# One block for three stages, an earlier first FFN matrix, and fused links in the arctanh chains

**Profile.** One profiled execution on the slowest core, in us unless ns is written; L12 is line 12 of the kernel. 1 busy time (PEld: TensorE's weight loads), 2 busy tenths in 40 slices (PEclk: granted clock), 3 DMA queues, 4 the chain that ended last, 5 costly groups with the idle time before them and its releaser, 6 DMA issues. The chain is left out here.

```text
span 278.4 us, 5164 instructions; the slowest of 8 cores (273.5 to 278.4 us)
## 1 busy us (share of the span) xinstructions
PE 185.0 (66%) x1972; PEld 97.7 (35%) x1972; DVE 209.2 (75%) x355; ACT 159.8 (57%) x227; POOL 163.1 (59%) x311
## 2 busy tenths in 40 slices
PE   0002044575831999859986999639669967979871
PEld 0001023253521445534442655314334423444430
DVE  3899999299952247894678956899475779798983
ACT  2881322165856003996957859057813599787730
POOL 2588994177801058877666977278730686763600
PEclk9999999998655799997999999966979999999997
DMA  6993159910001007350004776100000000001011
GB/s 122 280 337 141 54 187 241 305 49 5 5 2 27 0 16 287 81 221 2 0 0 92 235 278 189 39 0 0 4 0 0 4 1 0 0 0 40 0 39 74
DMA packets 7511, 23.39 MB, mean 84 GB/s; under 512 B 1584, under 2 KB 1584, under 8 KB 6320
## 3 DMA queue, kind: packets, MB, share of 16 engines
q1 hardware_dynamic: 7488, 23.08, 26.4%
HBM read 19.67 MB, written 1.05 MB: 74 GB/s over the span
## 5 line engine op out<-in xcount | busy, mean ns | idle before, releaser
L877 PE MATMUL ps<-wi,xT 128*128 128x512 f32 x96 | 46.2, 634 | 0.0
L1728 PE MATMUL ps<-w,wi 128*128 128x512 f16 x128 | 29.2, 379 | 3.6 <-ACT f_gate L1767 1.3
L165 ACT ACTIVATE slot<-slot,w_inv 128x2048 f32<-128x2048 f32 x12 | 23.2, 1992 | 14.0 <-DVE w_inv L161 14.0
L877 PEld LDWEIGHTS ps<-wi,xT 128*128 128x128 f32 x96 | 18.9, 204 | 21.9 <-issue 21.7
L1671 POOL TENSOR_TENSOR f_u3b<-f_vb,wi 128x512 f32<-128x512 f32 x15 | 19.2, 1287 | 9.7 <-ACT f_q3b L1748 5.3
L390 PE MATMUL ps<-w 128*32 128x32 f32 x512 | 13.8, 227 | 9.8 <-POOL first_of_third L521 6.4
L390 PEld LDWEIGHTS ps<-w 128*32 128x32 f32 x512 | 12.4, 138 | 21.8 <-issue 19.9
L1184 DVE TENSOR_REDUCE mneg<-ps 128x4 f16<-128x1024 f32 x16 | 18.7, 1212 | 1.1 <-PE ps L927 1.1
L1094 ACT ACTIVATE PT<-ps 128x1024 f32<-128x1024 f32 x16 | 15.4, 1022 | 6.6 <-PE ps L989 6.5
L361 PE MATMUL ps<-va,mats 128*128 128x256 f32 x16 | 8.5, 643 | 15.8 <-DVE va L593 15.8
L1728 PEld LDWEIGHTS ps<-w,wi 128*128 128x128 f16 x128 | 12.0, 98 | 19.5 <-ACT wi L1405 2.5
(11 more groups left out here) (257 smaller groups left out, 551.1 us busy)
## 6 DMA issues: line engine op xcount, KB each, us to landing
slot<-L_ffn_w SPq DMA_DIRECT2D x12, 1024.0 KB, 6.9
wi<-L_attn_W_in SPq DMA_DIRECT2D x4, 768.0 KB, 11.5
f_re<-w SPq DMA_DIRECT2D x4, 288.0 KB, 2.4
f_im<-w SPq DMA_DIRECT2D x4, 288.0 KB, 2.9
wo<-L_attn_W_out SPq DMA_DIRECT2D x1, 1024.0 KB, 16.5
wi<-L_ffn_g SPq DMA_DIRECT2D x1, 1024.0 KB, 8.3
out<-X SPq DMA_DIRECT2D x4, 256.0 KB, 2.0
small<-s4d_c SPq DMA_DIRECT2D x1, 512.0 KB, 7.1
```

The lines of the kernel that those rows point to most:

```text
L165: act.activation(self.piece(i), self.piece(i), ACT.Tanh, scale=self.inv[:, w:w + 1]).then_inc(self.squashed, 1)
L877: ins = pe.matmul(ps[:, bank, :], xT[:, k, tok], wi[:, k, cols], start=(k == 0), stop=(k == KD - 1))
L1728: ins = pe.matmul(ps[:, 2 * i + j % 2, :], qT[:, t, i, k, :], wT[:, k, 512 * j:512 * j + 512], start=(k == 0), stop=(k == KD - 1))
```

**Old kernel.**

| | us |
|---|---|
| median of 3 runs | 281.91 (281.07 to 283.35) |
| profiled execution, its own time | 280.61 |
| its span, slowest core (2) | 278.4 |
| spans of the other cores | 273.5 to 278.3 |
| PE busy | 185.0 (66%) |
| DVE busy | 209.2 (75%) |
| ACT busy | 159.8 (57%) |
| POOL busy | 163.1 (59%) |

**Task.**

```python
h = tok(log_dt, log_w_real, w_imag, C=x)        # state-space kernel: 2 * real(sum_n C_n * exp(n-th pole * l)), (16, 256, 512)
h = layernorm(h + attn(h))                      # attn: pre-norm, 16 heads of 32, RoPE, W_in (512, 1536), W_out, + h
h = layernorm(h + ffn(h))                       # out (16, 256, 512)

def ternary_quant(w):                           # for each of w1, w2, w3 (2048 x 512 elements each)
    s = mean(abs(w))                            # over the whole matrix
    return round(tanh(w / (s + 1e-8))) * arctanh(s)

def linear_bit(x, w, g):
    return act_quant(rmsnorm(x, g)) @ ternary_quant(w).T

def ffn(x):
    return linear_bit(silu(linear_bit(x, w1, g1)) * linear_bit(x, w2, g2), w3, g3)
```

**Modification.** The bodies of the three stages stay as they are but for the lines below; each stage's function now returns its five engine programs, and one block calls them in order. What the barriers ensured, four waits do. The first FFN matrix and the attention matrices change their place among the loads, the sums and squashes of the first matrix move, and the links of the arctanh chains take tensor operands in `tensor_scalar`, two operations a link.

```diff
--- one block for all
+        with nc.Block() as block:
...
+            @block.vector
+            def _(dve):
+                state_space.vector(dve)
+                attention.vector(dve)
+                feed_forward.vector(dve)
--- first stage, loads
-                sp.dma_start(mats[:], io["c_mats"]).then_inc(s_mats, 16)
+            sp.dma_start(mats[:, 0, :], io["c_mats"][:, 0, :]).then_inc(s_mats, 16)
...
-                attn.load(sp)
+            sp.dma_start(mats[:, 1:, :], io["c_mats"][:, 1:, :]).then_inc(s_more, 16)
+            attn.load_factors(sp)
+            for i in range(weights.QUARTERS):
+                weights.load(sp, 0, i)
+            attn.load_in(sp, 0)
                 for i in range(2):
                     sp.wait_ge(s_pow, 2 * (i + 1))
...
+                if i == 0:
+                    for k in range(1, KD):
+                        attn.load_in(sp, k)
-                for i in range(weights.QUARTERS):
-                    weights.load(sp, 0, i)
--- first stage, TensorE
-                    if k == STEPS - 1:
+                if k == 1:
                         pe.wait_ge(weights.set, 1)
-                        pe.wait_ge(s_x, B)
+                    pe.wait_ge(s_dup_out, outs(coefs_out[0]))
                         weights.sum_partitions(pe, 0)
--- first stage, ScalarE
                 sines(0)
                 sines(1)
+            weights.sum_abs(act, 0, 0)
+            weights.sum_abs(act, 0, 1)
                 sines(2)
                 rows_to_psum(0)
                 rows_to_psum(1)
+            weights.sum_abs(act, 0, 2)
                 sines(3)
+            weights.sum_abs(act, 0, 3)
                 for k in range(STEPS):
...
                     if 2 <= k < 2 + weights.QUARTERS:
-                        weights.sum_abs(act, 0, k - 2)
-                for i in range(weights.QUARTERS):
-                    weights.squash(act, 0, i)
+                    weights.squash(act, 0, k - 2)
--- first stage, VectorE
                     if k == 1:
+                    weights.invert(dve, 0)
                         coefficients(1)
...
-                weights.invert(dve, 0)
                 to_tokens(1)
--- attention, loads
                 sp.dma_start(front.ident16[:], io["c_ident16"]).then_inc(a_const, 16)
+            sp.wait_ge(*steps_done)
                 sp.dma_start(rope[:], io["c_rope"]).then_inc(a_const, 16)
                 sp.dma_start(KT[KM:KM + HEADS, :, :], io["c_onehot"]).then_inc(a_const, 16)
+            attn.load_out(sp)
--- attention, TensorE
-                attn.wait_loaded(pe)
                 transpose_x(First(), 0)
+            pe.wait_ge(attn.loaded, 16 * KD)
...
+                        pe.wait_ge(attn.out_loaded, 16)
--- attention, VectorE
                 front.dve_start(dve)
+            dve.wait_ge(*tokens_out)
                 first_norm.normalise(dve, 0, 0, xh[:, 0, :])
--- arctanh, a halving: 15 links before, 11 after
-        L(tt(rest, s, s, ALU.mult))
-        L(ts(rest, rest, -1.0, 1.0, ALU.mult, ALU.add))
-        L(ts(rest, rest, 1e-30, None, ALU.max))
+        L(ts(rest, s, s, -1.0, ALU.mult, ALU.mult))
+        L(ts(rest, rest, 1.0, 1e-30, ALU.add, ALU.max))
...
-        L(tt(x, root, root, ALU.mult))
-        L(tt(x, x, rest, ALU.mult))
+        L(ts(x, root, root, rest, ALU.mult, ALU.mult))
...
--- arctanh, the series: 16 links before, 9 after
         for k in (11, 9, 7, 5, 3, 1):
-            L(tt(sum_, sum_, square, ALU.mult))
-            L(ts(sum_, sum_, 1.0, 1.0 / k, ALU.mult, ALU.add))
-        L(tt(sum_, sum_, s, ALU.mult))
-        pool.tensor_scalar(self.out[:, w], sum_, 2.0 ** self.HALVINGS / 127, 0.0, ALU.mult, ALU.add).then_inc(self.done, 1)
+            L(ts(sum_, sum_, square, 1.0 / k, ALU.mult, ALU.add))
+        pool.tensor_scalar(self.out[:, w], sum_, s, 2.0 ** self.HALVINGS / 127, ALU.mult, ALU.mult).then_inc(self.done, 1)
```

More of the change, by code:

```diff
@@ L5 @@
+from collections import namedtuple
 from contextlib import ExitStack
@@ new lines, in sync @@
+        def sync(sp):
+            sp.dma_start(front.ident16[:], io["c_ident16"]).then_inc(a_const, 16)
+            sp.wait_ge(*steps_done)
+            sp.dma_start(rope[:], io["c_rope"]).then_inc(a_const, 16)
+            sp.dma_start(KT[KM:KM + HEADS, :, :], io["c_onehot"]).then_inc(a_const, 16)
+            attn.load_out(sp)
+            for w in (1, 2):
+                for i in range(weights.QUARTERS):
+                    weights.load(sp, w, i)
+            sp.wait_ge(a_v, 2 * B)
+            front.load(sp)
@@ new lines, in gpsimd, with it, sum_keys @@
+        def gpsimd(pool):
+            norm.constants(pool)
+            pool.memset(front.half[:], -0.5).then_inc(a_set, 1)
+            front.arctanh.constants(pool)
+            pool.wait_ge(a_set, 1)
+            first_norm.inverse_deviation(pool, 0, 1)
+            def it(c, cur, nxt, nn, prev):
+                def sum_keys(g):
+                    for y in (2 * g, 2 * g + 1):
+                        pool.wait_ge(a_exp, 8 * c + y + 1)
+                        if g >= 2 or prev:
+                            pool.wait_ge(a_pv, 4 * c + g - 1)
+                        pool.tensor_tensor(psum_ring[y % 4], PT[:, y % 4, :, 0, :], PT[:, y % 4, :, 1, :], ALU.add).then_inc(a_sum, 1)
+                first, second, third = (slice(w, w + 1) for w in range(3))
+                if c == 0:
+                    for _ in range(Arctanh.HALVINGS - 1):
+                        front.arctanh.halve(pool, first)
+                    front.arctanh.series(pool, first)
+                if nxt and cur:
+                    pool.wait_ge(a_rope[1], 4 * (c + 1))
+                if nxt:
+                    rotate(pool, Ring(c, cur, nxt, nn, prev), 0, a_rope[0], c + 1)
+                    low_parts(pool, c, 0)
+                if c == 1:
+                    for _ in range(Arctanh.HALVINGS - 1):
+                        front.arctanh.halve(pool, second)
+                if prev and cur:
+                    norm.inverse_deviation(pool, c - 1)
+                if c == 1:
+                    front.arctanh.series(pool, second)
+                    front.arctanh.start(pool, third)
+                    for _ in range(Arctanh.HALVINGS - 1):
+                        front.arctanh.halve(pool, third)
+                    front.power(pool, 0)
+                    front.power(pool, 1)
+                if cur and not direct(c):
+                    sum_keys(0)
+                    sum_keys(1)
+                    sum_keys(2)
+                if cur and not direct(c):
+                    sum_keys(3)
+                if nn and cur:
+                    for t in range(TT):
+                        first_norm.inverse_deviation(pool, c + 2, t)
+                if nxt and cur:
+                    low_parts(pool, c, 1)
+                if c == -1:
+                    front.arctanh.start(pool, first)
+                    front.arctanh.halve(pool, first)
+                if nn and not cur:
+                    for t in range(TT):
+                        first_norm.inverse_deviation(pool, c + 2, t)
+                if c == 1:
+                    front.arctanh.halve(pool, third)
+                if c == 0:
+                    front.arctanh.start(pool, second)
+                    front.arctanh.halve(pool, second)
+            run(pool, it)
@@ L1297, in attention_phase @@
-        return [(bank, ring_full[s], ring_free[s], n + 1) for bank, s, n in (last_outputs_in.of("O", t) for t in range(TT))]
+                                ins = pe.matmul(out[h][:, S:2 * S], ones, PT[:, (2 * g + h // 2) % 4, h % 2, kt, :],
+                                                start=(kt == 0), stop=(kt == 1), skip_group_check=True)
+                    else:
+                        pe.wait_ge(a_sum, 8 * c + 2 * g + 2)
+                        for h in range(4):
+                            ins = pe.matmul(out[h][:, S:2 * S], ones, psum_ring[(2 * g + h // 2) % 4][:, h % 2, :],
+                                            start=True, stop=True, skip_group_check=True)
@@ new lines, in context, with scores @@
+                    ins.then_inc(a_pv, 1)
+                def scores(y):
+                    if y >= 2:
+                        pe.wait_ge(a_exp, 8 * c + y - 1)
+                    for h in range(2):
+                        for kt in range(2):
+                            hh = 2 * y + h
+                            ins = pe.matmul(ps[:, 2 * (y % 2) + h, kt * S:(kt + 1) * S], KT[0:KM + HEADS, hh, kt * P:(kt + 1) * P],
+                                            QT[0:KM + HEADS, hh, :], start=True, stop=True)
+                    ins.then_inc(a_st, 1)
@@ new lines, in stacks @@
+                def stacks(i):
+                    t = i // 4
+                    if i == 0 and c == -1:
+                        pe.wait_ge(a_const, 3 * 16)
+                    if i % 4 == 0:
+                        pe.wait_ge(a_lo[t], 2 * (c + 2))
+                        pe.wait_ge(a_dup, 4 * (c + 1) + 2 * t + 2)
```

(245 more changed lines are left out.)

1657 lines of the change are left out of this document (667 added, 990 removed).

**Outcome.** The edit saved 5.0% of the run time.

The changed kernel takes 267.25 us (median; 266.87 to 268.27) where the kernel before, on the same chip, takes 281.49: a ratio of 0.9496, with a 95% interval of 0.9460 to 0.9532, or 14.2 us less (13.2 to 15.2). The forecast was 269.0 us.

A forecast was written before the change was run, and what follows sets the result against it. Bound: a chain of waits through all engines, TensorE busy 66% and VectorE 75%. Sum: 4.2 - 1.0 + 5.3 + 3.0 + 1.3 = 12.8 us off 281.9, so 269.0 us; range 264 to 275.

The forecast's parts named there:

- The pause in the steps: In the steps: first FFN matrix loaded in the prologue ends TensorE's 6.38 us pause and VectorE's 4.92 us loss; counted 4.2.
- the work that moves in: In the steps: the tanh table load and four short VectorE operations now fall inside, costing about 1.0 us.
- a stall elsewhere: In the steps: something else may stall there, so 4.2 us was counted of VectorE's 4.92.
- granted clock: TensorE's granted clock, 0.61 to 0.74 in some stretches, may take a little back or give some; no size given.
- The first seam: Squashing moves into the steps, nothing else holds the first normalisation; VectorE's 5.57 us wait goes, counted 5.3.
- The arctanh chains: GpSimd's chain ahead of the power gets shorter, taking VectorE's whole 3.49 us wait; counted 3.0.
- 15 links, or 4.1 us: GpSimd, ahead of the power: 7 + 4 + 4 links go, at 0.27 us each, if tensor operands cost no more.
- The second seam: Last series no longer ahead of the final inverse deviation, for which VectorE waited 1.30 us; with the barrier, 1.3.
- The way to slower: Prologue loads and first-seam output matrix stall instruction streams, 8 us each, and tanh table alternates: about 286 us; slower 0.02.

**Why the prediction was nearly right, and where a term was off.**

The main cause of the 14.2 us is the new place of the first FFN matrix. With its loads, sums and squashes moved alone, in three blocks and with the long chains, the kernel gained 10.0 us (8.1 to 12.0). It works at two places: the loads leave the steps, and the squashes leave the seam between the first two stages. (The forecast's sum, 12.8 us off 281.9, is 269.1 and not 269.0.)

**The pause in the steps.** The forecast: moving the load gives back 4.2 us of a wait of VectorE, less 1.0 for the work that moves in, so 3.2 net. Measured: 4.4 net between the slowest cores, 3.0 between the medians of the eight. TensorE stood still for 6.38 us inside one step's matmuls, waiting for no engine, while the DMA engines were full with the matrix; VectorE lost 4.92 on that core, 1.07 to 4.36 on the others, and nothing on any core of the changed kernel. Moving only the loads gave 4.3 us in the whole kernel; loading 3 MB of something else at the old time into the changed kernel brought a pause of 3.7 to 5.5 us back on every core and cost 3.2 us. So it is the traffic. The forecast held 0.7 back for a stall elsewhere, which didn't come. What moved in cost 1.8 us (VectorE waits 1.12 us for the total and spends 0.65 on the inverse mean); the tanh table, 1.28 us, and the squashes fell where VectorE did not wait for ScalarE. At the end of the steps 0.95 us came back between the slowest cores that the forecast had not counted; the rest lies in differences of tenths. From VectorE's last statistics to its last transposition, for which it waits for TensorE, it was 2.90 us before and 1.95 after, and TensorE's 128 matmuls in that stretch were busy for 2.23 us at a granted clock of 0.50 (the level of 1.2 GHz) and for 1.50 at 1.00 (2.4 GHz). So most of this is the clock, which differs from core to core there: in the changed kernel the stretch took 1.95 to 2.36 us on the three cores at 1.00 and 2.28 to 2.88 on the five at 0.50.

The Trainium skill, page "Runtime: NRT & Kernel Launch", section "Instruction fetch mechanics", says that an engine's instructions are streamed in blocks of 16 KiB through a DMA queue of its own, and that crossing a block is mostly hidden. The trace agrees with the first: by its list of DMA queues (packets, MB, share; the same line before and after) a queue of the kind "instruction" moved about 17 KB with each packet.

```profile
q8 instruction: 15, 0.25, 0.4%
```

If the pause is such a crossing, the trace agrees with the second only where the DMA engines are idle (0.48 us at the same place); where they were full, 6.38 us were not hidden, and the measurement decides. That the pause is a late block of instructions fits this but was not seen directly, as no row ties a packet to the pause.

**The first seam.** The forecast: 5.3 us, the wait for the squashes and the block's end as one term. Measured: 5.6. VectorE waited 5.57 us for four squashes on ScalarE of 7.68 us to end the block. The runs part the two: three blocks with the squashes moved wait only 0.36 us there, while one block with the squashes left in place gained 3.4 us in the whole kernel, because ScalarE's half of the next stage's input still stood behind them (86.67 us, before 89.29). Moving the work out of the seam was nearly all. Once that was done, one block for the whole kernel was worth 0.5 us by the ratios, which is not clear of the noise, and 1.4 by the medians.

**The arctanh chains.** The forecast: of the chain of one-column operations on GpSimd that ends in a power VectorE waits for, 15 links go, 4.1 us, and with them the whole wait of 3.49, counted as 3.0. Measured: 1.5 in the trace, on every core, and 1.7 when the long chains were put back. This is the term that was mis-sized, and the step that failed is "15 links, or 4.1 us ... if a link with operands from tensors costs no more". It costs more. A plain link (tensor by tensor, or a tensor with two constants) is busy for 0.19 us and the next follows at 0.27; a `tensor_scalar` with a tensor in place of one of its two constants takes 0.26 and 0.36, with tensors for both 0.33 and 0.42. A halving went from 15 links in 4.86 us to 11 in 4.48, a series from 16 in 5.34 to 9 in 3.13. And the halving that runs beside VectorE's busiest stretch got longer, 7.26 to 8.35 us. Before, it began only behind VectorE's copy into QT (185.49 to 186.71 us; the halving at 187.12), beside which the last link of the series had taken 1.13 us. Behind the shorter series it begins at 174.91, ahead of that copy. Its links in the changed kernel, and one of them again in the next halving; then VectorE's operations of the same time:

```profile
175.58 1.70 POOL L1570 TENSOR_TENSOR arctanh<-arctanh 128x1 f32<-128x1 f32 x1
...
178.61 1.70 POOL L1573 TENSOR_SCALAR arctanh<-arctanh 128x1 f32<-128x1 f32 x1
180.40 1.05 POOL L1574 TENSOR_SCALAR arctanh<-arctanh 128x1 f32<-128x1 f32 x1
...
185.32 0.34 POOL L1573 TENSOR_SCALAR arctanh<-arctanh 128x1 f32<-128x1 f32 x1
```

```profile
175.45 1.22 DVE L1234 COPY QT<-mrow 16x4096 f16<-16x4096 f16 x1
...
178.98 1.28 DVE L1363 TENSOR_TENSOR qs<-X,wi 128x512 f32<-128x512 f32 x2
180.18 1.22 DVE L176 TENSOR_SCALAR first_of_third<-slot 128x2048 f16<-128x2048 f32 x1
```

A link of one column that takes 0.19 to 0.56 us elsewhere takes up to 1.70 there. The Trainium skill, page "SBUF — State Buffer", section "SBUF: two separate sides", says that VectorE and GpSimd share one pair of ports, held for a whole instruction by whichever starts first, and that on VectorE's side this holds for operations in a two-port mode or with two inputs in SBUF. These rows fit, with 1.70 us against 0.34 for the same link (L1573) beside the product of two tensors of L1363; which of the other operations hold the ports, no run here separates. So the sum of the chain is -2.2 (series), +1.1, -0.4 (halvings): 1.5 us, and VectorE still waits 1.99 us for the power.

**The second seam.** The forecast: 1.3 us, the wait for the last inverse deviation behind the last series. Measured: 2.1 us from the power to the normalisation (2.9 between the medians), of which 0.5 was lost again in the feed-forward stage. Two waits fell, and the forecast had counted one. VectorE's wait of 1.30 us for the inverse deviation fell to 0.29, as the last series now runs at the end of the attention stage. Its wait of 1.63 ahead of the residual, for the end of the block, fell to 0.43. The row before, and then the row after:

```profile
215.43 0.69 DVE L1506 SCALAR_TENSOR_TENSOR z<-ps,X 128x512 f32<-128x512 f32 x1 [1.63 <-PEq L784]
```

```profile
202.85 0.69 DVE L1513 SCALAR_TENSOR_TENSOR z<-ps,X 128x512 f32<-128x512 f32 x1 [0.43 <-PE ps L917]
```

Either change does the first: in three blocks the short series alone brought it to 0.29, and one block with the long series to 0.28. Only the second needs the one block.

**The sum.** The main errors stood against each other: between the slowest cores 1.2 us too little in the steps and 0.8 at the second seam, 1.5 too much at the chains; so 269.0 against 267.25 is closer than its terms, and that is luck. The way to slower that the forecast named, stalls from the crowded prologue and from the output matrix at the first seam, did not come: the first product of the steps started at 36.78 us, before at 37.18, and VectorE's wait for the first projection was 3.80 us, before 3.58. The tanh table was loaded once in the steps, not again and again. The mean granted clock of the slowest cores was 0.921 before and 0.923 after, so over the whole span no gain is put down to it; at the end of the steps, as said, it gave most of 0.95 us.

**What to carry to other kernels.**

Where the chain of waits runs through a seam between stages, look first at what the last engine there is doing, and move that; here that gave 5.6 us, and removing the meeting itself 0.36 where all engines arrive together. In this kernel an engine idle with the releaser "issue" (it waited for nothing that the profile shows) inside a run of like instructions, while the DMA row was full, was a price of the bulk load; where you see the same, try the load at a time when no long run of small instructions is under way. In a chain of tiny operations count time, not links, and price the fused form from its own row. Compare more than the two slowest cores: here they put the gain in the steps at 4.4 us, the medians of eight at 3.0.

**What the runs showed of the hardware.**

- TensorE paused 2.8 to 6.4 us inside a stream of small matmuls while the core's DMA engines had a share of 0.92 to 1.07 (from 44 to 48 us), at about the same place on all eight cores, and 0.7 us or less where they had a share of 0.02 or 0.03. With loads that ended shortly before or inside the pause it was 0.6 to 2.8 us.
- On GpSimd a one-column tensor_scalar with two constants took 0.19 us (0.22 to 0.24 with a maximum), with a tensor for one of them 0.26, with tensors for both 0.33 to 0.34.
- The same small GpSimd operations took up to 1.70 us beside VectorE's large ones.
- 128 small matmuls and their weight loads kept TensorE busy for 2.23 us at a granted clock of 0.50, and for 1.50 at 1.00.
- The end of a block at which all engines arrive together held VectorE for 0.36 us.
